# First edge layer: order of TensorE's work, place of the turns, and the ELU as exponential plus rectified line

## The edit

On TensorE, `hidden1` comes first in each turn of the loop, `turn_src` is done for the group after (k + 1) and ahead of `hidden2`, and `turn_x1` moves from lag 3 to lag 4. ScalarE's and VectorE's lists are put in an order to match. ScalarE now writes two tiles from each hidden product, exp(v + b) and relu(v + b), and counts them by halves, so that the products wait for one half's reading and not for the whole ELU. VectorE makes min(exp, 1) + relu in one instruction of 1,024 columns from SBUF, in place of a clamp (min, minus 1) and two instructions that read PSUM. This ELU is larger by 1 than before; the constant is taken out of the later biases: by Wf's column sums, formed once at the start, from the bias of `hidden2`'s exponential, and by `b2b_less` for the output. The diff, cut:

```diff
@@ start of the kernel
+                act.wait_ge(wf_s, 1)
+                nc.scalar.activation(less_wf[:, :], B[1][:, 0:2], ACT.Copy, scale=-1.0).then_inc(wf_n, 1)
...
+                dve.wait_ge(wf_n, 1)
+                dve.wait_ge(floats, 2)
+                nc.vector.tensor_tensor(b0[:, 6:8], b0[:, 6:8], less_wf[:, :], ADD).then_inc(floats, 1)
...
+                        pe.wait_ge(wf_c, 1)
+                        for c in range(2):
+                            for q in range(2):
+                                last = nc.tensor.matmul(B[1][:, c:c + 1], Wf[:, q, c * P:(c + 1) * P], ones[:, 0:1], start=(q == 0), stop=(q == 1))
+                        last.then_inc(wf_s, 1)
@@ first_edges
+            above1, above2 = hid3, hid4
@@ turn_src
-                        after(pe, x1_c, g - 4)
+                        after(pe, x1_c, g - 5)
@@ hidden1 (hidden2 alike, with exp2_d)
-                        after(pe, elu1_d, g - 1)
                         for h in range(2):
+                            after(pe, exp1_d, 2 * g + h - 2)
                             nc.tensor.matmul(H1[h][:, :], W1a[:, 0, halves[h]], xsT[u], start=True, stop=False)
                             last = nc.tensor.matmul(H1[h][:, :], W1a[:, 1, halves[h]], eaT[u], start=False, stop=True)
-                        last.then_inc(hid1_d, 1)
+                            last.then_inc(hid1_d, 1)
@@ turn_dst, turn_x1
-                        after(pe, dst_c, g - 1)
...
-                        after(pe, src_c, min(g + 3, EGR - 1))
+                        after(pe, src_c, min(g + 4, EGR - 1))
@@ TensorE's list
+                    turn_src(0)
                     for k in range(EGR + 4):
-                        staged(k, EGR, turn_src)
-                        staged(k - 4, EGR, output2)
-                        staged(k - 2, EGR, output1)
                         staged(k, EGR, hidden1)
                         staged(k - 1, EGR, turn_dst)
+                        staged(k - 4, EGR, turn_x1)
+                        staged(k - 2, EGR, output1)
+                        staged(k - 4, EGR, output2)
+                        staged(k + 1, EGR, turn_src)
                         staged(k - 1, EGR, hidden2)
-                        staged(k - 3, EGR, turn_x1)
@@ exp1 (exp2 alike)
-                        after(act, hid1_d, g)
                         after(act, scan_d, g - 1)
                         for h in range(2):
-                            last = nc.scalar.activation(hid1[g % 2][:, h, :], H1[h][:, :], ACT.Exp, bias=b0[:, h:h + 1])
-                        last.then_inc(exp1_d, 1)
+                            after(act, hid1_d, 2 * g + h)
+                            nc.scalar.activation(hid1[g % 2][:, h, :], H1[h][:, :], ACT.Exp, bias=b0[:, h:h + 1])
+                            last = nc.scalar.activation(above1[g % 2][:, h, :], H1[h][:, :], ACT.Relu, bias=b0[:, h:h + 1])
+                            last.then_inc(exp1_d, 1)
@@ ScalarE's list
+                    copy_src(0)
                     for k in range(EGR + 6):
-                        staged(k, EGR, copy_src)
+                        staged(k, EGR, exp1)
                         staged(k - 1, EGR, copy_dst)
-                        staged(k, EGR, exp1)
+                        staged(k - 4, EGR, copy_x1)
+                        staged(k + 1, EGR, copy_src)
                         staged(k - 3, EGR, normalise1)
                         staged(k - 5, EGR, normalise2)
                         staged(k - 1, EGR, exp2)
-                        staged(k - 3, EGR, copy_x1)
@@ add_bias: b2b_bc becomes b2b_less
@@ less1 and elu1 (less2 and elu2 alike)
-                        after(dve, exp1_d, g)
-                        nc.vector.tensor_scalar(hid1[g % 2][:, :, :], hid1[g % 2][:, :, :], 1.0, -1.0, MIN, ADD).then_inc(min1_d, 1)
...
-                        after(dve, min1_d, g)
-                        for h in range(2):
-                            last = nc.vector.scalar_tensor_tensor(hid1[g % 2][:, h, :], H1[h][:, :], b0[:, h:h + 1], hid1[g % 2][:, h, :], ADD, MAX)
-                        last.then_inc(elu1_d, 1)
+                        after(dve, exp1_d, 2 * g + 1)
+                        nc.vector.scalar_tensor_tensor(hid1[g % 2][:, :, :], hid1[g % 2][:, :, :], 1.0, above1[g % 2][:, :, :], MIN, ADD).then_inc(elu1_d, 1)
@@ VectorE's list
                         staged(k - 1, EGR, add_bias)
-                        staged(k - 4, EGR, residual2)
                         staged(k - 3, EGR + 2, powers)
-                        staged(k - 4, EGR, stats2)
                         staged(k - 3, EGR, shift1)
                         staged(k - 5, EGR, shift2)
-                        staged(k, EGR, less1)
                         staged(k, EGR, elu1)
-                        staged(k - 4, EGR, eps2)
                         staged(k - 2, EGR, residual1)
                         staged(k, EGR, segment_sums)
                         staged(k - 2, EGR, stats1)
+                        staged(k - 4, EGR, residual2)
+                        staged(k - 2, EGR, eps1)
+                        staged(k - 4, EGR, stats2)
                         staged(k, EGR, means)
-                        staged(k - 1, EGR, less2)
-                        staged(k - 2, EGR, eps1)
+                        staged(k - 4, EGR, eps2)
                         staged(k - 1, EGR, elu2)
```

More of the change, by code:

```diff
@@ L262, in build @@
         agg = [sb(f"agg{u}", [P, 2, GR]) for u in range(2)]
+        hid4 = [sb(f"hid_d{u}", [P, 2, GR]) for u in range(2)]
         r2N = [sb(f"r2N{u}", [P, J, D]) for u in range(2)]
@@ L347, in build @@
         w_in, keys_in, consts, ints, floats, tp, tpe, raw_st, iot, made, wf_p, wf_c, mset, raw_out = ph.sems(14)
+        wf_s, wf_n = ph.sems(2)
+        less_wf = f3[:, 52:54]
         raw_i = big[:, 0:3, 0:P].bitcast(I32)
@@ L454, in _ @@
                 nc.vector.memset(inv_e[:, :], 1.0).then_inc(floats, 1)
-                dve.wait_ge(floats, 7)
+                dve.wait_ge(floats, 8)
             @block.tensor
@@ L1817, in first_edges @@
             ph = Phase()
-            (src_t, src_c, hid1_d, exp1_d, min1_d, elu1_d, same_d, scan_d, mean_d, dst_t, dst_c, hid2_d, exp2_d, min2_d, elu2_d,
+            (src_t, src_c, hid1_d, exp1_d, elu1_d, same_d, scan_d, mean_d, dst_t, dst_c, hid2_d, exp2_d, elu2_d,
              out1_d, sum1_d, st1_d, eps1_d, rstd_d, shift1_d, x1_d, x1_t, x1_c,
-             out2_d, sum2_d, st2_d, eps2_d, shift2_d, x2_d, biased_d, set_d, root_d) = ph.sems(33)
+             out2_d, sum2_d, st2_d, eps2_d, shift2_d, x2_d, biased_d, set_d, root_d) = ph.sems(31)
             keys_in, inv_in = ph.sems(2), ph.sems(2)
@@ L1928, in hidden2 @@
                         after(pe, mean_d, g)
-                        after(pe, elu2_d, g - 1)
                         for h in range(2):
+                            after(pe, exp2_d, 2 * g + h - 2)
                             nc.tensor.matmul(H2[h][:, :], W2a[:, 0, halves[h]], xdT[u], start=True, stop=False)
@@ L1933, in hidden2 @@
                                 last = nc.tensor.matmul(H2[h][:, :], Wf[:, c, halves[h]], mean[u][:, c, :], start=False, stop=(c == 1))
-                        last.then_inc(hid2_d, 1)
+                            last.then_inc(hid2_d, 1)
                     def output1(g):
@@ L1973, in copy_src @@
                         after(act, src_t, g)
-                        after(act, hid1_d, g - 2)
+                        after(act, hid1_d, 2 * (g - 2) + 1)
                         nc.scalar.activation(xsT[u], TA[:, :], ACT.Copy)
@@ L1978, in exp1 @@
                     def exp1(g):
-                        after(act, hid1_d, g)
                         after(act, scan_d, g - 1)
                         for h in range(2):
-                            last = nc.scalar.activation(hid1[g % 2][:, h, :], H1[h][:, :], ACT.Exp, bias=b0[:, h:h + 1])
-                        last.then_inc(exp1_d, 1)
+                            after(act, hid1_d, 2 * g + h)
+                            nc.scalar.activation(hid1[g % 2][:, h, :], H1[h][:, :], ACT.Exp, bias=b0[:, h:h + 1])
+                            last = nc.scalar.activation(above1[g % 2][:, h, :], H1[h][:, :], ACT.Relu, bias=b0[:, h:h + 1])
+                            last.then_inc(exp1_d, 1)
                     def copy_dst(g):
                         after(act, dst_t, g)
-                        after(act, hid2_d, g - 2)
+                        after(act, hid2_d, 2 * (g - 2) + 1)
                         nc.scalar.activation(xdT[g % 2], TA[:, :], ACT.Copy).then_inc(dst_c, 1)
                     def exp2(g):
-                        after(act, hid2_d, g)
                         after(act, out1_d, g - 2)
                         for h in range(2):
-                            last = nc.scalar.activation(hidB[g % 2][:, h, :], H2[h][:, :], ACT.Exp, bias=b0[:, 6 + h:7 + h])
-                        last.then_inc(exp2_d, 1)
+                            after(act, hid2_d, 2 * g + h)
```

(21 more changed lines are left out.)

## The program it belongs to

```python
msg = concatenate([x[row], edge_attr], axis=1)
h = elu(msg @ W1a + b1a) @ W1b + b1b
agg = segment_sum(h, col) / maximum(counts, 1)
out = elu(concatenate([x, agg], axis=1) @ W2a + b2a) @ W2b + b2b
x = layernorm(x + out)          # then the second layer's linear map and its layernorm
```

## Where the time went without the edit

| | us |
|---|---|
| median of 3 runs | 4288.9 (4285.85 to 4299.72) |
| profiled execution, its own time | 4288.98 |
| profiled execution, span of the trace | 4287.2 |
| mean granted TensorE clock, share of full speed | 0.929 |

### Its profile

How to read it: one execution, slowest core, us unless ns; L and a number is a source line. 1 busy time by engine, 2 the same in 40 slices (tenths; PEclk the granted TensorE clock), 3 DMA queues, 4 the chain that set the end, 5 groups by cost and what they waited for, 6 DMA issues and landing times. The chain is left out here.

```text
span 4287.2 us, 56451 instructions
## 1 busy us (share of the span) xinstructions
PE 3450.8 (80%) x14981; PEld 2177.4 (51%) x14981; DVE 3277.7 (76%) x7731; ACT 2366.4 (55%) x4868; POOL 2837.8 (66%) x2541
## 2 busy tenths in 40 slices
PE   5688888838886666699979999999699769687984
PEld 3466666614443666344435555555344368565431
DVE  6888888847886788556638999999698779696873
ACT  2498888814443677432337777777233346222852
POOL 1378888757773888677737877878567644362556
PEclk9899999969998888799989999999899879898998
DMA  2254454533332777445433334443344379685983
GB/s 88 87 147 146 138 146 138 146 93 103 106 107 72 213 221 221 131 130 147 135 101 123 123 133 130 131 133 116 106 127 136 95 212 270 156 194 129 304 256 109
DMA packets 463623, 621.61 MB, mean 145 GB/s; under 512 B 71541, under 2 KB 220204, under 8 KB 463308
## 3 DMA queue, kind: packets, MB, share of 16 engines
q1 hardware_dynamic: 402700, 534.09, 39.8%
q0 software_dynamic: 54912, 83.37, 9.0%
q10 hardware_dynamic: 5696, 0.55, 0.1%
HBM read 402.95 MB, written 218.46 MB: 145 GB/s over the span
## 5 line engine op out<-in xcount | busy, mean ns | idle before, releaser
L1158 PE MATMUL ps<-big,Whh 128*128 128x512 f32 x1176 | 537.5, 594 | 0.5 <-ACT big L1363 0.5
L1578 PE MATMUL ps<-big,We 128*128 128x512 f32 x800 | 354.6, 597 | 5.7 <-DVE big L1728 4.3
L1158 PEld LDWEIGHTS ps<-big,Whh 128*128 128x128 f32 x1176 | 212.9, 191 | 213.8 <-issue 210.8
L1191 POOL TENSOR_TENSOR big<-big 128x512 f32<-128x512 f32 x196 | 245.1, 1271 | 70.9 <-ACT big L1185 70.9
L609 POOL DMA_INDIRECT me<-node_tab,ix x208 | 231.2, 1112 | 70.6 <-issue 48.6
L616 POOL DMA_INDIRECT meta<-me,rank_ix x208 | 224.0, 1077 | 63.1 <-issue 60.9
L1728 DVE SCALAR_TENSOR_TENSOR big<-r2N,zN 128x512 f32<-128x512 f32 x400 | 254.1, 688 | 9.8 <-ACT zN L1639 5.8
L1201 POOL TENSOR_TENSOR big<-big 128x512 f32<-128x512 f32 x98 | 141.5, 1463 | 159.5 <-DVE big L1196 159.5
L1578 PEld LDWEIGHTS ps<-big,We 128*128 128x128 f32 x800 | 151.1, 192 | 188.7 <-issue 182.4
L1176 DVE SCALAR_TENSOR_TENSOR big<-ps,bhh,hid 128x512 f32<-128x512 f32 x196 | 146.0, 745 | 99.9 <-ACT hid L1169 96.2
L1168 ACT ACTIVATE hid<-ps,brz 128x512 f32<-128x512 f32 x196 | 134.7, 687 | 133.5 <-PE ps L1158 128.3
(11 more groups left out here) (423 smaller groups left out, 10692.6 us busy)
## 6 DMA issues: line engine op xcount, KB each, us to landing
xN<-x_tab SPq DMA_DIRECT2D x196, 256.0 KB, 3.6
h_tab<-yN SPq DMA_DIRECT2D x124, 256.0 KB, 2.4
krow<-key_row SPq DMA_DIRECT2D x100, 256.5 KB, 4.6
agg<-in_xt SPq DMA_DIRECT2D x98, 256.0 KB, 3.4
big<-x_tab SPq DMA_DIRECT2D x98, 256.0 KB, 3.3
x_tab<-hid SPq DMA_DIRECT2D x98, 256.0 KB, 3.7
agg<-x_tab SPq DMA_DIRECT2D x98, 256.0 KB, 2.8
x_tab<-zN SPq DMA_DIRECT2D x98, 256.0 KB
```

Source lines behind the costliest of these rows:

```text
L1158: last = nc.tensor.matmul(bank[:, :], Whh[:, l, c * D:(c + 1) * D], h, start=True, stop=not both)
L1191: nc.gpsimd.tensor_tensor(self.d[u], h[u], self.n[u], SUB).then_inc(self.dd, 1)
L1578: last = nc.tensor.matmul(MS[:, :], We[:, l * NTYPE + t, :], masked[g % 2][:, t, :], start=(t == 0), stop=(t == NTYPE - 1))
```

## Expected

The prediction took GpSimd's twelve gathers a group, with their stretch by VectorE, to bound the first edge layer. Steady groups net zero and ramp and drain save 4 us: 4289 - 4 = 4285 us, range 4250 to 4310.

## On the chip

The edit hardly moved the run time (-0.15%).

| | before | after |
|---|---|---|
| median of 20 runs each, us | 4289.67 (4281.28 to 4303.07) | 4284.43 (4275.53 to 4291.03) |
| profiled execution: span of the trace, us | 4287.2 | 4276.3 |
| first gather of the edge stage to the end of its last, us | 421.3 | 419.3 |
| end of the last gather to the next stage's first, us ("the drain") | 56.0 | 49.0 |

The ratio after to before is 0.9985, 95% interval 0.9978 to 0.9992: about 6.4 us faster (4289.67 x 0.0015), give or take 3. In the two profiled executions the edge stage is 9.0 us shorter (2.0 + 7.0). The rest of the 10.9 us between the spans lies outside it: the stage starts 4.2 us earlier (905.34 against 909.51 us), and what follows it takes 2.3 us longer.

The account below looks back on a forecast made before the run.

Parts of the forecast that it names:

- GpSimd is never held and sets the 17 us a group; the plain gathers alone would take 15.0: First edge layer: GpSimd's twelve gathers, never held by another engine, set 17.03 us a group; twelve plain ones take 15.0 us.
- TensorE, ScalarE and VectorE all have slack: Within the 17 us group these engines have slack, so shortening their chains does not change the period.
- Two gathers a group are stretched by VectorE working from SBUF: Two of twelve gathers take 1.69 and 2.15 us, held at their start by VectorE: the other 2 us a group.
- the second stretched gather: The 2.15 us gather of a group, read as starting just ahead of the clamp and ending 0.83 us after it.
- Losing the clamps takes 0.3 us or so a group, and the longer ELU could give it back: net zero: Gather stretch in steady groups: removing clamps could save about 0.3 us a group, the longer SBUF-only ELU return it; net zero.
- the slower outcome: Both new SBUF-only instructions catch a gather's start: 0.8 us more a group, 20 us over 25 groups, 4309 us; chance 0.24.
- Ramp and drain give 4 us, from two ELU chains 1 us shorter each and a tighter order: Ramp and drain of the edge layer, where groups run serially: shorter ELU chains and tighter order save 4 us in all.

## Review

### Why the prediction was right in its time, and where its reading was not

The main cause of the small gain: the change took the chain through TensorE, ScalarE and VectorE from 16.87 to 13.0 us a group (each measured with four of the twelve gathers gone), but GpSimd's twelve gathers, with what VectorE adds to them, take about 17 us a group before and after. With four of the twelve gathers moved to a plain DMA the changed kernel is 110 us faster than the kernel before (ratio 0.9744), while the kernel before, with the same move, does not change (0.9998). The whole change with all its gathers gave 6.4 us (ratio 0.9985, 0.9978 to 0.9992): 4284.43 us where 4285 was forecast.

- *GpSimd is never held and sets the 17 us a group; the plain gathers alone would take 15.0.* That GpSimd is never held and would take 15.0 us held: with VectorE's long instructions cut, a group took 15.1 us and GpSimd still had nothing but its own 0.30 us between gathers. That it alone sets the 17 us did not hold for the kernel before, as the next step shows.
- *TensorE, ScalarE and VectorE all have slack.* This step failed, for the kernel before. It was read from busy shares (305.56, 166.20 and 305.55 us of 380). With eight gathers a group in place of twelve, the kernel before kept 16.87 us a group and 4285.09 us: its engines' waits for each other filled the time, and slack there was 0.16 us a group. With only the engines' lists put in the new order, TensorE's waits for ScalarE and VectorE gave way to waits for gathers (49.4 of 49.5 us in 340 us), while with the new ELU alone 50.4 us stayed with ScalarE and VectorE and 13.1 with gathers. By these waits it is the order that gave the slack; how long either chain takes with fewer gathers was not measured. Two limits stood side by side, and lifting either alone showed nothing of its size. The miss did not move the forecast time, because the change lifted the limit that the forecast left out and stopped at the one that it named.
- *Two gathers a group are stretched by VectorE working from SBUF.* This held, and the runs show the condition. With both operands of the ELU in SBUF, 30.8 of 44.4 us of stretch (what the 300 gathers take over their usual 0.94 us each) ended with the ELU. With one operand in PSUM, in two half-length instructions that together take 1.28 us in place of 1.22, none did, and the kernel took 4257.36 us. One reading was short: the second stretched gather began under the means, not just ahead of the clamp, and was held through both. The Trainium skill states this rule, on the page "SBUF — State Buffer", section "Who interferes with whom": an instruction of VectorE with two SBUF inputs contends with one of GpSimd that reads SBUF, and one with at most one such input does not, outside the fast modes that use both ports. This case's trace agrees: a gather that started 0.19 us after the ELU took 1.85 us by the first form, and one that started 0.27 us after it took 0.94 us by the second.
- *Losing the clamps takes 0.3 us or so a group, and the longer ELU could give it back: net zero.* The net held: 46.5 us of stretch before, 44.4 after, and a gathers' span 2.0 us shorter. Its terms did not, and that they cancelled was luck of position. The clamps' own time was some 16 of the 46.5 us, 0.6 us a group, twice the forecast. The new ELU held 30.8 us, 1.2 a group, four times the forecast. What made up for it was not in the forecast: the means held some 13 us before and 3.1 after, the scan 16.8 and 10.4, as gathers met them elsewhere. So the condition of the slower outcome, that both new instructions catch a gather, came true (22 and 19 gathers in 25 groups) without the 20 us that it was priced at. With only the engines' lists reordered and the clamps kept, the stretch that ended with the clamps was 9.8 us, and the kernel was 17 us faster (ratio 0.9960).
- *Ramp and drain give 4 us, from two ELU chains 1 us shorter each and a tighter order.* The sign held; the size was 7.0 us in the drain (from the end of the last gather to the next stage's first) of the profiled pair. The new ELU alone gave 2.9 us of it and the new order alone 1.4; the remaining 2.7 came only with both. The traces show where. With the new order and the old ELU, TensorE's output products of the last two groups wait 4.45 and 3.09 us for VectorE's ELU; with the new ELU they wait 1.74 and 2.18 us, and then take 2.05 and 2.80 us in place of 3.48 and 3.62, at a higher granted clock (1.00 and 0.72 against 0.56 and 0.53). Together that is 5.9 us, and the two drains differ by 5.6. That the forecast came within 1 us is luck too: the drain's 3 us more, the gathers' 2 us and the moves outside this stage are each larger.

So the ELU in the form of the change, with its waits, costs time here. Against the new order of the lists alone its gathers' span is 11.1 us longer (419.3 against 408.1) and its drain 5.6 us shorter; over the whole kernel the ratio is 0.9985 against 0.9960, with intervals that do not meet. With its second operand left in PSUM the whole change gains: 0.9933.

### What to carry to other kernels

Busy shares do not show slack: an engine that is 80% busy can be on a chain without any, and an engine that waits for no one can still be one of two limits. Before a forecast says that only one thing binds, ask of the idle time of the others who ended it; here 31.4 us of TensorE's idle time ended with ScalarE's copy and 1.9 with a gather, so TensorE was not waiting for GpSimd. Where GpSimd issues gathers back to back, an instruction of VectorE is priced also by its operands and its place: here one operand left in PSUM took the time of all gathers from 419.3 to 396.9 us, though the instructions were no shorter.

### What the runs showed of the hardware that was not expected

- A gather that is held costs the wait and nothing else: it ends 0.82 us after the instruction of VectorE that held it (0.75 after a scan), and an unheld one takes 0.94 us, so by my estimate it is caught some 0.12 us after its start. Scan, means, comparison and ELU with both operands in SBUF hold it, and so does the clamp, which has one SBUF operand and ran 1,024 columns in 0.69 us, where the two-operand ELU took 1.23 us for as many. The Trainium skill, page "SBUF — State Buffer", section "Who interferes with whom", counts fast forms of such one-operand instructions among those that contend; the trace agrees.
- Two scans issued back to back let a held gather in between them: the one of 1127.96 us ended 0.75 us after the first scan, while the second still ran. Not every pair does: the gather of 1153.24 in the kernel before, held by the means, was held on through the clamp that followed them at once.
- TensorE's granted clock fell from 0.99 to 0.92 in the stretch 960 to 1300 us, though it was busy 280 us and not 273. A group's waits, 0.7 to 1.5 us each in three places before, are now in one place and up to 5.7 us long: after 5.71 us idle a transpose took 0.42 us in place of 0.27 and a pair of matmuls 1.88 in place of 1.02, the lower of its two levels (1.2 GHz); the granted clock of 1145.9 to 1150 us is 0.57. In the steady groups nothing shows that it cost time, since GpSimd does not wait for TensorE there. In the last group it did: 5.67 us in place of 3.62 for the first fourteen matmuls, on the way into the drain.
